# Decay inputs in a transfer of their own, early vector work by halves, and decay masks moved behind z0

**Profile.** How to read it: one execution, slowest core, us unless ns; L and a number is a source line. 1 busy time by engine, 2 the same in 40 slices (tenths; PEclk the granted TensorE clock), 3 DMA queues, 4 the chain that set the end, 5 groups by cost and what they waited for, 6 DMA issues and landing times.

```text
span 81.5 us, 1747 instructions; the slowest of 8 cores (80.9 to 81.5 us)
## 1 busy us (share of the span) xinstructions
PE 69.4 (85%) x650; PEld 45.6 (56%) x651; DVE 68.3 (84%) x172; ACT 51.1 (63%) x118; POOL 24.0 (29%) x32
## 2 busy tenths in 40 slices
PE   4997788599999779999899999999799999977120
PEld 1332635285746535557776556448596888766010
DVE  0079999999995997999699867997798999998870
ACT  0653355969999996998849946556653075269200
POOL 7200000000199999980490000000000910084000
PEclk9999999999999999999999999999999999999965
DMA  0649999999993000068999800000000000000001
GB/s 23 175 125 239 172 258 361 352 273 312 292 337 122 7 0 0 0 68 157 213 201 225 165 8 0 8 0 0 0 0 0 8 0 0 8 0 4 0 0 64
DMA packets 2458, 8.51 MB, mean 104 GB/s; under 512 B 530, under 2 KB 1298, under 8 KB 1938
## 3 DMA queue, kind: packets, MB, share of 16 engines
q1 hardware_dynamic: 1872, 6.17, 25.8%
q0 software_dynamic: 288, 2.10, 13.2%
q10 hardware_dynamic: 290, 0.14, 0.6%
HBM read 8.27 MB, written 0.13 MB: 103 GB/s over the span
## 4 chain that ended last, share of the span: by engine, by line
PE 42%; DVE 37%; ACT 8%; issue 4%; DMA 4%; DVEq 1%
ACT probs L463 5%; DVE bwd_even L959 4%; DMA small<-in_small 4%; PE bank L579 4%; PE bank L620 4%; PE bank L824 3%; DVE fwd_even L961 3%; DVE row_max L1061 3%; PE bank L854 3%; PE bank L573 3%; PE bank L835 3%; PE bank L653 2%; PE bank L692 2%; PE bank L747 2%; DVE probs L1251 2%
## 5 line engine op out<-in xcount | busy, mean ns | idle before, releaser
L413 ACT ACTIVATE wmask<-consts,numbers 128x128 f32<-128x128 f32 x32 | 9.9, 392 | 0.8 <-DVE numbers L1032 0.8
L407 ACT ACT_TABLE_LOAD x6 | 7.7, 1283 | 2.3 <-issue 2.2
L330 POOL TENSOR_TENSOR eu<-eu,fk 128x512 f32<-128x512 f32 x2 | 2.9, 1472 | 19.6 <-DVE bwd_odd L959 19.6
L573 PE MATMUL bank<-consts_bf 128*128 128x512 bf16 x24 | 6.7, 381 | 0.6 <-DVE q_heads L1068 0.4
L586 PE MATMUL bank<-still 128*128 128x512 bf16 x14 | 5.9, 600 | 1.1 <-POOL still L318 1.1
L383 POOL TENSOR_TENSOR fwd_odd<-fwd_odd,bwd_odd 128x256 f32<-128x256 f32 x1 | 0.6, 640 | 20.3 <-PE bank L854 20.3
L961 DVE TENSOR_TENSOR_SCAN fwd_even<-numbers,seq 128x256 f32<-128x256 f32 x8 | 6.5, 823 | 0.0
L463 ACT ACTIVATE probs<-bank 128x1024 f32<-128x1024 f32 x6 | 5.8, 1022 | 0.8 <-PE bank L579 0.8
L1251 DVE TENSOR_TENSOR probs<-bank,wmask 128x1024 f32<-128x1024 f32 x4 | 4.9, 1220 | 0.5 <-PE bank L854 0.5
L959 DVE TENSOR_TENSOR_SCAN bwd_even<-seq,numbers 128x255 f32<-128x255 f32 x8 | 5.2, 662 | 0.0
L961 DVE TENSOR_TENSOR_SCAN fwd_odd<-numbers,seq 128x256 f32<-128x256 f32 (+1 forms) x8 | 5.1, 674 | 0.0
(11 more groups left out here) (246 smaller groups left out, 183.5 us busy)
## 6 DMA issues: line engine op xcount, KB each, us to landing
switch<-in_switch SPq DMA_DIRECT2D x1, 2048.0 KB, 15.5
wmask<-in_own POOLq DMA_DIRECT2D x2, 1024.0 KB, 11.8
weights<-in_weights SPq DMA_DIRECT2D x1, 1280.0 KB, 19.5
weights<-in_weights SPq DMA_DIRECT2D x1, 768.0 KB, 7.6
weights<-in_weights SPq DMA_DIRECT2D x1, 512.0 KB, 9.3
consts<-in_consts SPq DMA_DIRECT2D x1, 405.5 KB, 8.1
fk<-in_fside SPq DMA_DIRECT2D x1, 256.0 KB, 3.4
x<-in_x SPq DMA_DIRECT2D x1, 256.0 KB, 2.8
```

Source lines behind the costliest of these rows:

```text
L407: A.add_instruction(mybir.InstLoadActFuncSet(name=nc.get_next_instruction_name(), act_func_set_id=which))
L413: A.activation(wmask[:, h], const("negd"), ACT.Exp, scale=lam[:, h:h + 1]).then_inc(s["wmask"], 1)
L573: mm(four(base + g, n), identb, mask[kind].unsqueeze(1).to_broadcast([P, 512 // n, n]), start=True, stop=False)
```

**Old kernel.**

| what | value |
|---|---|
| median of 3 runs | 83.29 us (83.19 to 83.42) |
| the profiled execution's own time | 83.41 us |
| its span, slowest core | 81.5 us (80.9 to 81.5) |
| busy: PE, DVE, ACT, POOL | 85%, 84%, 63%, 29% |
| mean granted TensorE clock of the cores | 0.976 to 0.994 |
| first scan starts | 6.22 us |
| k heads of output block 1 evicted | 21.11 us |
| last mask matmul of the second score unit starts | 24.18 us |
| maxima of the second score unit start | 25.74 us |

**Reference program.**

```python
def _bi_wkv(r, k, v, w, u, time_emb):          # r = x, k = v = side input
    tf = sigmoid(sum(time_emb, -1))
    decay = exp(-exp(w)) * (0.5 + 0.5 * tf)
    ek = exp(minimum(k, 30.0)); ekv = ek * v
    nf, df = forward scan  a = a * decay + (ekv, ek)
    nb, db = the same in reverse
    euk = exp(minimum(u + k, 30.0))
    num = nf + nb - ekv + euk * v
    den = df + db - ek + euk
    return sigmoid(r) * (num / maximum(den, 1e-08)) * (0.8 + 0.2 * tf)

def _L0_attn_ref(x, Wq, Wk, Wv, Wo):           # x is z0; 16 heads of 16
    q, k, v = x @ Wq.T, x @ Wk.T, x @ Wv.T
    w = softmax(causal(q @ k.T / sqrt(16)))
    return (w @ v) @ Wo.T

# layer 1 attention: w_mat[h, i, j] = w[h] ** max(i - j - 1, 0) for i > j
```

**Modification.** The decay rates `w` and the conditioning row leave the array `small` for an array `lead` (72 columns), loaded first, ahead of ScalarE's table load; `small` and the identity are issued after the table load, the offset later still. The key clip and its exponential go by channel blocks. The clips of the decay vectors, the x gate, the last numerator scan and the clamps of lam change their places on VectorE. The q and k projections take channel block 0 of z0 for all four outputs first, then block 1. Of the first eight decay masks six now stand directly ahead of the head evictions behind the wait for `lam`, and two after them.

```diff
+        lead = sb("lead", [P, 2 * LAYERS + NCOND])
@@ ScalarE @@
+            act.dma_start(lead[:], d["lead"]).then_inc(s["in_lead"], 16)
+            load(EXP_LN_SET)
             act.dma_start(small[:], d["small"]).then_inc(s["in_small"], 16)
             act.dma_start(consts[:, 0:P], d["consts"][:, 0:P]).then_inc(s["in_ident"], 16)
-            act.dma_start(offset[:], d["offset"]).then_inc(s["in_offset"], 16)
-            load(EXP_LN_SET)
 
             act.wait_ge(s["params"], 1)
             link(A.activation(dw, cw, ACT.Exp))
+            act.wait_ge(s["params"], 2)
             A.activation(tf, csum, ACT.Exp, scale=-1.0)
             A.activation(dw, dw, ACT.Exp, scale=-1.0).then_inc(s["decays"], 1)
-            act.wait_ge(s["clipped"], 1)
-            A.activation(seq[:, 1], seq[:, 0], ACT.Exp).then_inc(s["ek"], 1)
-
+            for k in range(NB):
+                act.wait_ge(s["clipped"], k + 1)
+                A.activation(seq[:, 1, k], seq[:, 0, k], ACT.Exp).then_inc(s["ek"], 1)
+
+            act.wait_ge(s["u_added"], 1)
+            A.activation(eu[:, 0, 1], eu[:, 0, 0], ACT.Exp).then_inc(s["euk"], 1)
             act.wait_ge(s["in_x"], 16)
             A.activation(sig[:, 0], x[:], ACT.Exp, scale=-1.0).then_inc(s["x_exp"], 1)
-            act.wait_ge(s["u_added"], 1)
-            A.activation(eu[:, 0, 1], eu[:, 0, 0], ACT.Exp).then_inc(s["euk"], 1)
-            A.activation(lamc, lamc, ACT.Exp)
-            A.activation(lam, lam, ACT.Exp).then_inc(s["lam_raw"], 1)
+            act.dma_start(offset[:], d["offset"]).then_inc(s["in_offset"], 16)
             for k in range(NB):
                 act.wait_ge(s["den_max0"], k + 1)
                 link(A.activation(rec[:, 0, k], den0[:, k], ACT.Ln))
                 A.activation(rec[:, 0, k], rec[:, 0, k], ACT.Exp, scale=-1.0).then_inc(s["rec0"], 1)
+            act.wait_ge(s["lam_clipped"], 1)
+            A.activation(lamc, lamc, ACT.Exp)
+            A.activation(lam, lam, ACT.Exp).then_inc(s["lam_raw"], 1)
-            act.wait_ge(s["lam"], 1)
-            act.wait_ge(s["in_consts"], 16)
-            decay_mask(0, 8)
...
+            act.wait_ge(s["lam"], 1)
+            act.wait_ge(s["in_consts"], 16)
+            decay_mask(0, 6)
             heads("q", qe, 0, 4, False)
             heads("k", ke, 0, 5, True)
             own_keys(1)
             heads("q", qe, 1, 4, False)
             heads("k", ke, 1, 5, True)
+            decay_mask(6, 8)
@@ TensorE @@
-            project("q", 0, 4)
-            project("k", 0, 5)
-            project("q", 1, 6)
-            project("k", 1, 7)
+            pe.wait_ge(s["z0"], 1)
+            project("q", 0, 4, 0)
+            project("k", 0, 5, 0)
+            project("q", 1, 6, 0)
+            project("k", 1, 7, 0)
+            pe.wait_ge(s["z0"], NB)
+            project("q", 0, 4, 1).then_inc(s["q_full"], 1)
+            project("k", 0, 5, 1).then_inc(s["k_full"], 1)
+            project("q", 1, 6, 1).then_inc(s["q_full"], 1)
+            project("k", 1, 7, 1).then_inc(s["k_full"], 1)
@@ VectorE @@
-            dve.wait_ge(s["in_small"], 16)
-            V.tensor_scalar(cw, col(W_COL[0], 2 * LAYERS), 80.0, None, ALU.min)
-            link(V.reduce_sum(csum, col(COND_COL, 64), axis=X))
+            dve.wait_ge(s["in_lead"], 16)
+            V.tensor_scalar(cw, lead[:, 0:2 * LAYERS], 80.0, None, ALU.min).then_inc(s["params"], 1)
+            link(V.reduce_sum(csum, lead[:, 2 * LAYERS:2 * LAYERS + NCOND], axis=X))
             V.tensor_scalar(csum, csum, LEAST_SUM, None, ALU.max).then_inc(s["params"], 1)
-            V.tensor_scalar(lamc, col(DECAY_COL, NB), 80.0, None, ALU.min)
-            V.tensor_scalar(lam, col(TD_COL, H1), 80.0, None, ALU.min).then_inc(s["params"], 1)
             dve.wait_ge(s["in_fside"], 16)
-            V.tensor_scalar(seq[:, 0], fk[:], 30.0, None, ALU.min).then_inc(s["clipped"], 1)
+            for k in range(NB):
+                V.tensor_scalar(seq[:, 0, k], fk[:, k], 30.0, None, ALU.min).then_inc(s["clipped"], 1)
...
             scan(0, 1, True, 0).then_inc(s["bwd_den0"], 1)
             V.tensor_scalar(gain, csum, -0.2, -0.8, ALU.mult, ALU.add)
+            dve.wait_ge(s["in_small"], 16)
             add_u(0)
+            V.tensor_scalar(lamc, col(DECAY_COL, NB), 80.0, None, ALU.min)
+            V.tensor_scalar(lam, col(TD_COL, H1), 80.0, None, ALU.min).then_inc(s["lam_clipped"], 1)
+            dve.wait_ge(s["ek"], NB)
             scan(0, 1, False, 1).then_inc(s["fwd_den0"], 1)
             scan(0, 1, True, 1).then_inc(s["bwd_den0"], 1)
             ekv = step(V.tensor_tensor(seq[:, 0], seq[:, 1], fk[:], ALU.mult))
-            dve.wait_ge(s["x_exp"], 1)
-            x_gate = step(V.tensor_scalar(sig[:, 0], sig[:, 0], MOST_EXP, 1.0, ALU.min, ALU.add))
...
             after(ekv)
             scan(0, 0, False, 0).then_inc(s["fwd_num0"], 1)
-            after(x_gate)
+            dve.wait_ge(s["x_exp"], 1)
+            link(V.tensor_scalar(sig[:, 0], sig[:, 0], MOST_EXP, 1.0, ALU.min, ALU.add))
             den_max(0)
...
-            off0 = off_by(0)
+            scan(0, 0, True, 1).then_inc(s["bwd_num0"], 1)
+            for k in range(NB):
+                after(off_by(k))
+                after(newton(k))
+                gated(k)
             dve.wait_ge(s["lam_raw"], 1)
             V.tensor_scalar(lamc, lamc, LEAST_LAM, MOST_LAM, ALU.max, ALU.min)
             V.tensor_scalar(lam, lam, LEAST_LAM, MOST_LAM, ALU.max, ALU.min).then_inc(s["lam"], 1)
-            after(off0)
-            rec0 = newton(0)
-            off1 = off_by(1)
-            after(rec0)
-            scan(0, 0, True, 1).then_inc(s["bwd_num0"], 1)
-            gated(0)
-            after(off1)
-            after(newton(1))
-            gated(1)
             add_u(1)
```

More of the change, by code:

```diff
@@ L57 @@
 EXPONENT, FP8_LEAST, RAISE = 0x7F800000, 2.0 ** -6, 1.5 * 2.0 ** 20
[L59 to L64, removed]
+NCOND = 64
+U_COL = {l: 2 * l for l in range(LAYERS)}
+MAA_COL = {"k": 8, "v": 10, "r": 12, "g": 14}
+GAMMA_COL, BETA_COL, B3_COL, DECAY_COL = 16, 18, 20, 22
+SWB_COL = 24
 TD_COL = SWB_COL + E
@@ L616, in _, with project @@
             pe.wait_ge(s["in_qkv"], 16)
[L617 to L622, removed]
+            def project(name, o, at, k):
+                return mm(bk(at)[:, 0:T], mat(name + "0")[:, k, o * P:(o + 1) * P], z0[:, k],
+                          start=(k == 0), stop=(k == NB - 1))
             def row_scores(u, ready):
@@ L988, in _ @@
             link(V.tensor_scalar(dec, dw, dfac, None, ALU.mult))
+            dve.wait_ge(s["bwd_padded"], 1)
             dve.wait_ge(s["ek"], 1)
-            dve.wait_ge(s["bwd_padded"], 1)
             scan(0, 1, False, 0).then_inc(s["fwd_den0"], 1)
@@ L1358, in core_arrays @@
     b, half = divmod(core, 2)
-    cols = [h[f"{n}_{w}"] for w in "wu" for n in ("L0_cond", "L0_cond2", "L1_cond", "L1_cond2")]
+    layers = ("L0_cond", "L0_cond2", "L1_cond", "L1_cond2")
+    rates = np.concatenate([h[f"{n}_w"].reshape(NB, P).T for n in layers], axis=1)
+    lead = np.concatenate([rates, np.tile(h["cond_512"][b][None, :], (P, 1))], axis=1)
+    cols = [h[f"{n}_u"] for n in layers]
     cols += [h[f"L1_attn_time_maa_{n}"].reshape(C) for n in "kvrg"]
@@ L1363, in core_arrays @@
     vecs = np.concatenate([c.reshape(NB, P).T for c in cols], axis=1)
-    row = np.concatenate([h["cond_512"][b], h["L0_ffn_switch_b"], h["L1_attn_time_decay"].ravel(),
+    row = np.concatenate([h["L0_ffn_switch_b"], h["L1_attn_time_decay"].ravel(),
                           h["L1_ffn_weight_scale"].reshape(1),
@@ L1370, in core_arrays @@
     less = -(t[:, None] % 32 == D0 * (1 - np.arange(2)[None, :])).astype(np.float32)
-    return {"small": np.concatenate([vecs, np.tile(row[None, :], (P, 1)), heads, parity, less], axis=1).astype(np.float32),
+    return {"lead": lead.astype(np.float32), "small": np.concatenate([vecs, np.tile(row[None, :], (P, 1)), heads, parity, less], axis=1).astype(np.float32),
             "fown": by_partition(h["fside_BxSxS_0"][b].T[:, half * OWN:half * OWN + OWN]),
```

**Estimate beforehand.** It took one chain to bound the kernel up to the first attention's scores: small's landing, VectorE's scans, z0, projections, ScalarE's evictions. 1.72 - 0.37 = 1.35 us later, so 83.29 + 1.35 = 84.6 us, range 83.6 to 85.2.

**Effect.** Change in run time: +1.6%.

The changed kernel takes 84.75 us where the kernel before takes 83.3: its two runs gave 84.81 and 84.69 us, and the ratio of the two kernels was measured as 1.0157, with a 95% interval of 1.0092 to 1.0222; the quotient of the two medians is 1.0174, inside that interval. The change makes the kernel 1.3 to 1.5 us slower.

The account below looks back on a forecast made before the run.

Parts of the forecast that it names:

- The step behind z0: ScalarE, z0 to value eviction: six masks ahead of the head evictions, two more after, end the value eviction 1.72 us later.
- The step ahead of z0: Start to z0: lead lands near 3.3 us, decay factors begin 0.77 us sooner, z0 is complete about 0.37 us sooner.
- What gave the start's gain back: VectorE, decay factors to z0: newly exposed work, decay-vector clips 0.15 us, x gate 0.14, Newton steps in a row 0.11.
- The projections by halves: TensorE around z0: half the passes run ahead, the last ends about 0.8 us sooner after z0, but ScalarE can't use it.

**Why the prediction was right, and which of its terms missed.**

The prediction said 84.6 us, with 83.6 to 85.2 as its range; the kernel takes 84.75. It said that the end moves by one term behind z0 (+1.72 us) less one ahead of it (-0.37). The mechanism behind z0 held, with a term that was 0.4 us too large; the gain ahead of z0 wasn't there at all, and z0 came 0.08 us later. The two misses are of nearly the same size and offset each other in the sum (1.3 + 0.08 for 1.72 - 0.37), so it is luck that the forecast comes as close as 0.15 us.

**The main cause.** The change moves eight decay masks, 2.4 us of ScalarE's time that nothing needs before the second layer, from a stretch ahead of z0 in which ScalarE is idle to the stretch behind z0 in which it isn't. lam's exponentials and clamps, which the masks need, move with them. The changed kernel with only these put back took 83.5 us, 0.9986 of the kernel before (0.9945 to 1.0027); the kernel before with only these moved took 84.65 and 84.73 us. So the move makes the loss, in either surroundings, and the rest of the change is worth nothing measurable.

**Why two microseconds of ScalarE cost 1.3.** From z0's completion to the first exponentials of the attention the kernel before needs 31.41 - 16.28 = 15.13 us, and the changed kernel 32.96 - 16.54 = 16.42. Before, ScalarE waited in this stretch 0.79 us for the first projection, 0.18 for the value projection and 0.78 for the scores. The loss of 1.3 us is there when the value eviction starts (7.24 us after z0 before, 8.54 after the change), and by the starts of ScalarE's instructions it is made up so: the first head eviction starts 1.17 us later after z0 (1.96 for 0.79), as six masks stand where 0.79 us of waiting stood and ScalarE still waits 0.19 for lam; the head evictions take 0.17 less (3.74 for 3.91), as they follow one another closely; two masks take 0.58; and the work from there to the value eviction takes 0.28 less (2.26 for 2.54), of which 0.18 is the wait that is gone. That gives 1.17 - 0.17 + 0.58 - 0.28 = 1.30 us.

Putting the masks elsewhere in this stretch didn't help. With the same masks behind the head evictions the maxima of the second score unit came 1.24 us sooner after z0 (9.52 for 10.76), but the exponentials started 16.63 us after z0 for 16.42, and the kernel took 84.83 us, because ScalarE then sat idle for 1.28 us behind z0 and worked on without a wait. So two limits stand close to each other: the way over the evictions and the scores, which the prediction had, and ScalarE's own work up to the exponentials, which it didn't mention. Whether masks placed behind the first exponentials would cost less was not tried.

**The step behind z0: right, its size 0.4 too large.** The prediction had the six masks begin 0.17 us after z0 and take 1.85; they began 0.19 after it and took 1.86. It had the value eviction end 9.55 us after z0 instead of 7.83, which is 1.72 later; it ended 9.15 us after z0 (25.69 - 16.54), and on one and the same core the loss behind z0 is 1.3 us. The mis-sized part is the evictions and masks in a row: it was added up from whole durations and spans of the kernel before, while in the changed kernel every input is ready and an instruction starts before the one ahead of it has ended. The first head eviction started 1.96 us after z0, not 2.05, 0.09 ahead of the end of the last mask; from the start of the first head eviction to the end of the last there are 4.04 us before (17.07 to 21.11) and 3.87 after (18.50 to 22.37); and from there to the end of the value eviction, without the two masks and the wait, 2.83 before and 2.73 after. In the page of the changed kernel a mask's own duration is 404 ns on average and the five masks ahead of the value eviction take 1.46 us in the chain, which is 0.29 each: neighbours overlap by 0.11 us. The Trainium skill, ScalarE: Activation LUTs, section What ACT_TABLE_LOAD costs, states an overlap of about 93 ns between ACTIVATEs back to back; the trace agrees, with 0.11.

**The step ahead of z0: missed.** The prediction had lead land near 3.3 us because it has half of small's bytes, the decay factors begin 0.77 us sooner, and z0 come 0.37 us sooner. lead landed at 4.21, after 3.49 us, where small took 3.54, and z0 was complete 0.08 us later than before on the same core (0.07 in the median over the eight cores, 16.22 for 16.15). On the eight cores lead was first used 0.25 us sooner than small in the median (3.92 for 4.17). With nothing behind lead on its queue this came another 0.07 sooner, and a transfer of 37.5 KB sent later took 3.0 us; what sets the rest of its time was not tested. On core 1 in both profiles the decay factors began 0.42 us sooner (5.15 for 5.57), not 0.77: lead's first use came 0.24 sooner than small's, and 0.18 came from the exponential of the rates, which no longer waits for the sum of the conditioning row. The Trainium skill, DMA: Bandwidth & Descriptors, section Anatomy of one DMA — SWDGE (gpsimd) path, puts a fixed cost of about 2.0 us, whatever the size, on a transfer issued by that path. These transfers were issued from ScalarE, so no run here shows that figure; they took 3.0 to 3.5 us, and have in common with it that the size matters little: half the bytes were worth about 0.2 us.

**What gave the start's gain back: nearly as predicted.** From the decay factors to z0's end the chain takes 16.28 - 5.38 = 10.90 us before and 16.54 - 5.15 = 11.39 after, 0.49 more, where the prediction had 0.40 of new work on VectorE: the clips of the decay vectors, which before ran while VectorE had to wait for ScalarE anyway, 0.16; the x gate, which now has to be complete before the denominator starts, with its denominator and the scan 1.47 us for 1.25 with the wait that stood ahead of it, 0.22; Newton steps in a row and the rest, 0.1.

**The projections by halves: as predicted.** The prediction had the last pass end 0.8 us sooner after z0, and ScalarE unable to use it. With block 0 of z0 projected for all four outputs first, TensorE started ahead of z0's second block, and the last pass ended about 2.5 us after z0 instead of 3.3. ScalarE couldn't use it: TensorE then waited 1.29 us for the head evictions. With the masks put back the kernel had these halves and was no faster than the kernel before: the first projection of an output is then complete later after z0 (first eviction 1.28 us after it instead of 0.79), ScalarE's chain starts with it, and the value eviction ended 7.90 us after z0 instead of 7.84.

**What to carry to other kernels.**

Work that nothing needs soon belongs into a stretch where its engine is idle. What a move into a fuller stretch costs is at most the work's own time, less the waits that it can really fill on the way to the next hand-over, and less what the instructions gain when they follow one another without gaps: here 2.4 us of masks cost 1.3. Before an engine's chores are moved around inside a full stretch, add up its work and its waits from the last input to the next hand-over: here that work left no room for 2.4 us more, and the two orders that were tried took 84.75 and 84.83 us. And cutting a small transfer in half hardly made it land sooner: 36 KB instead of 73.5 were worth about 0.2 us of 3.5.

**What the runs showed that was not expected.**

Delaying the issue of a small transfer can cost far more than the delay. In one run of the changed kernel ScalarE waited for the landing of lead before it issued small and the identity. On core 4 the identity of 64 KB landed 3.3 us after its issue in the kernel before (issued at 1.16), 3.5 in the changed kernel (1.64), and 8.5 in this run (4.30), just behind 768 KB of weights that SyncE's queue had issued at 4.14. A delay of 2.7 us made TensorE's first matmul with the identity start at 12.80 instead of 6.62, and the kernel took 91.3 us. The Trainium skill, DMA: Bandwidth & Descriptors, section Issuing engines are not separate DMA queues, states that transfers of different issuing engines run on the same 16 DMA engines and interleave; the trace fits that, with 8.5 us for 3.5, though no run took the weights away to show that they are the cause.
